# A fused attention and quantised-MLP layer: the batch loop unrolled, the later batches normalised inside it, and the weights unpacked in 16 bits

**Profile.** The page is one execution under the profiler, slowest core; times in us unless marked ns, Lnnn a source line. Parts: engine busy times, 40 slices in busy tenths (PEclk is TensorE's granted clock), DMA queues, the critical chain, the costliest instruction groups (busy, mean ns, idle before and its releaser), DMA issues.

```text
span 1353.4 us, 27550 instructions
## 1 busy us (share of the span) xinstructions
PE 1166.7 (86%) x8368; PEld 856.6 (63%) x8368; DVE 869.7 (64%) x2662; ACT 734.3 (54%) x1502; POOL 552.8 (41%) x611
## 2 busy tenths in 40 slices
PE   1233799999999899899999799899998899999997
PEld 1222686576667786576667686566666786676666
DVE  6897497575744497575744497575833587575733
ACT  1222346666674446666674446666673446666673
POOL 4353254434243263434243263434343364434333
PEclk9555899999999999999999999999999999999999
DMA  8344621322011621312011611312011611312011
GB/s 178 111 156 147 200 63 49 92 60 56 25 41 49 183 53 49 92 59 56 25 41 49 186 49 51 100 49 56 25 41 49 201 35 56 95 48 56 25 41 63
DMA packets 87222, 103.42 MB, mean 76 GB/s; under 512 B 13088, under 2 KB 75040, under 8 KB 87072
## 3 DMA queue, kind: packets, MB, share of 16 engines
q1 hardware_dynamic: 72352, 86.86, 22.0%
q10 hardware_dynamic: 14720, 14.68, 3.6%
HBM read 52.89 MB, written 48.24 MB: 75 GB/s over the span
## 4 chain that ended last, share of the span: by engine, by line
PE 56%; issue 14%; DVE 8%; DMA 6%; ACT 2%; POOL 2%; SPq 1%; DVEq 0%; ACTq 0%; POOLq 0%
PE bank L885 17%; PE bank L953 10%; PE bank L939 9%; PE bank L986 9%; PE bank L920 8%; DMA QS<-qk_parts 3%; PE bank L905 2%; DMA QS<-MT 2%; DVE MX L797 1%; DVE A L845 1%; DVE A L856 1%; DVE MX L800 1%; PE bank L912 1%; PE bank L929 1%; POOL A L688 1%
## 5 line engine op out<-in xcount | busy, mean ns | idle before, releaser
L729 ACT ACTIVATE PR<-bank 128x512 f32<-128x512 f32 (+3 forms) x768 | 357.0, 493 | 275.1 <-PE bank L939 270.6
L800 DVE CUSTOM_DVE_ANT_0 junk<-bank,causal 128x128 bf16<-128x128 f32 (+3 forms) x512 | 244.4, 485 | 95.9 <-issue 90.8
L688 POOL TENSOR_TENSOR A<-A,U 128x512 f32<-128x512 f32 x128 | 163.9, 1280 | 337.6 <-DVE A L856 337.6
L920 PE MATMUL bank<-KS,QS 96*128 96x512 bf16 (+3 forms) x768 | 240.2, 336 | 37.1 <-DMA QS<-qk_parts 19.7
L986 PE MATMUL bank<-WD,HI 128*128 128x256 f32 x1024 | 251.2, 312 | 15.9 <-POOL LO L692 15.9
L939 PE MATMUL bank<-QS,KS 99*128 99x512 bf16 (+3 forms) x768 | 242.1, 336 | 8.8 <-DMA QS<-MT 4.6
L885 PE MATMUL bank<-xT,WU 128*128 128x256 f32 x1536 | 247.5, 300 | 0.0
L885 PE MATMUL bank<-xT,WG 128*128 128x256 f32 x1536 | 244.5, 299 | 0.0
L885 PEld LDWEIGHTS bank<-xT,WG 128*128 128x128 f32 x1536 | 205.6, 190 | 24.6 <-issue 18.9
L797 DVE TENSOR_REDUCE MX<-bank 128x1 f32<-128x512 f32 x256 | 176.0, 688 | 69.1 <-PE bank L920 68.0
L885 PEld LDWEIGHTS bank<-xT,WU 128*128 128x128 f32 x1536 | 207.2, 191 | 20.7 <-issue 10.7
(11 more groups left out here) (86 smaller groups left out, 1275.8 us busy)
## 6 DMA issues: line engine op xcount, KB each, us to landing
KS<-qk_parts SPq DMA_DIRECT2D x32, 384.0 KB, 6.4
QS<-qk_parts SPq DMA_DIRECT2D x32, 384.0 KB, 7.2
xn_parts<-XS SPq DMA_DIRECT2D x20, 512.0 KB, 5.6
xT<-xn_parts ACTq DMA_DIRECT2D x20, 512.0 KB, 3.9
head_outputs<-OD SPq DMA_DIRECT2D x32, 256.0 KB, 2.1
qk_parts<-PR SPq DMA_DIRECT2D x16, 384.0 KB, 2.6
qk_parts<-PT SPq DMA_DIRECT2D x16, 384.0 KB, 2.6
X<-in_L_attn_encodings SPq DMA_DIRECT2D x4, 1024.0 KB, 17.4
```

Of the source, the lines that this page charges most:

```text
L688: nc.gpsimd.tensor_tensor(A[:, i % 2, :], A[:, i % 2, :], U[:], ALU.mult).then_inc(product, 1)
L729: nc.scalar.activation(PR[:, t % 2, h, 0:512 - off], wbank[use % 2][:, 0:512 - off], ACT.Exp, scale=0.25).then_inc(w_free, 1)
L800: nc.vector.tensor_tensor_reduce(out=junk[:, use % 2, 0:w], in0=bank[:, 0:w], in1=causal[:, 512 - w:], scale=1.0, scalar=LOWEST, op0=ALU.a ...
L920: last = nc.tensor.matmul(dst[:, 0:k1 - k0], QS[0:KS_ROWS, g % 2, h, qb * P:(qb + 1) * P], KS[0:KS_ROWS, g % 2, h, k0:k1], start=True, sto ...
```

**Old kernel.**

| what | before |
|---|---|
| median of 3 runs | 1357.98 us (1357.39 to 1360.83) |
| span of the profiled execution | 1353.4 us |
| busy: PE (matmul) | 1166.7 us, 86% |
| busy: VectorE / ScalarE / GpSimd | 869.7 / 734.3 / 552.8 us |
| chain that ended last, by engine | PE 56%, issue 14%, DVE 8%, DMA 6% |

**Computes.**

```python
def _layernorm(x, axis=-1, eps=1e-05):
    m = jnp.mean(x, axis=axis, keepdims=True)
    v = jnp.var(x, axis=axis, keepdims=True)
    return (x - m) / jnp.sqrt(v + eps)

def dequant_nvfp4(W_packed, scales, block=32):      # W_packed int32, one byte of two codes in each
    N = W_packed.shape[0]
    low = W_packed & 15
    high = W_packed >> 4 & 15
    idx = jnp.stack([low, high], axis=-1).reshape(N, -1)
    vals = NVFP4_LUT[idx]                           # 0 .5 1 1.5 2 3 4 6 and their negatives
    K = vals.shape[1]
    return (vals.reshape(N, K // block, block) * scales[:, :, None]).reshape(N, K)
...
xn = _layernorm(x)
qkv = xn @ w_attn + b_attn                          # 256 -> 768
attn = softmax(causal(q @ k.T / 4)) @ v             # per batch and head
gate, up = xn @ Wg.T, xn @ Wu.T                     # 256 -> 2048
out = x + (attn @ w_proj + b_proj) + (gelu(gate) * up) @ Wd.T
```

**Modification.**

- The loop over the batches becomes a Python loop: the steps of the four batches follow each other in the program, and every wait is on a constant. What carried the loop is gone: the first increments of all semaphores, the small "carrier" transfers and GpSimd additions, and VectorE's `tick` memsets (one of them ahead of each masked row maximum).
- The setup block normalises batch 0 alone, in two halves, straight into `xT` (which now lives from the start), so that the four transfers that filled `xT` at the start of the second block are gone. The transfers of the other batches' tokens into the setup are gone as well.
- Batches 1 to 3 are normalised in the pass before theirs, in four units of 256 tokens with three steps each: `ln_load` (a transfer), `ln_stats` (VectorE) and `ln_turn` (four TensorE transposes into `vbank`, a ScalarE copy, a VectorE subtraction, a store). The refills now wait for those stores and come later in the body.
- The root of the variance is taken by VectorE with a bit trick and three Newton steps (12 linked small instructions), and no longer by ScalarE's Sqrt, a reciprocal and one Newton step.
- Unpacking a chunk: VectorE works on 16-bit words with five instructions (mask, shift-or, sign, magnitude, or) in the place of four 32-bit ones; GpSimd's two 32-bit additions are gone, and GpSimd does the multiplication with the scales that VectorE did.

```diff
+    for _ in range(3):                      # inverse_root, all on VectorE, each step linked
+        step(nc.vector.scalar_tensor_tensor(out=work, in0=out, scalar=-0.5, in1=out, op0=ALU.mult, op1=ALU.mult))
+        step(nc.vector.tensor_tensor(work, work, var, ALU.mult))
+        step(nc.vector.scalar_tensor_tensor(out=out, in0=work, scalar=1.5, in1=out, op0=ALU.add, op1=ALU.mult))
...
+    ORDER = ("codes", 0), ("codes", 1), ("norm", 0), ("low", 0), ("codes", 2), ("norm", 1), ("attn", 0), *(
+        s for c in range(1, NC) for s in (("low", c), ("codes", c + 2)) if s[1] < NC)
...
-                    for i, (shift, mask) in enumerate(((2, 0x1C), (4, 0x80), (6, 0x1C00), (8, 0x8000))):
-                        last = nc.vector.tensor_scalar(CODE[:, c % 2, i, :], PK[:, c % 2, :], shift, mask,
-                                                       ALU.logical_shift_left, ALU.bitwise_and)
+                    nc.vector.tensor_scalar(BYTE[:, c % 2, :], code16, 0xFF, None, ALU.bitwise_and).then_inc(spread, 1)
+                    dve.wait_ge(spread, c + 1)
+                    link(nc.vector.scalar_tensor_tensor(out=BOTH[:, c % 2, :], in0=BYTE[:, c % 2, :], scalar=4,
+                                                        in1=BYTE[:, c % 2, :], op0=ALU.logical_shift_left,
+                                                        op1=ALU.bitwise_or))
...
-                    nc.gpsimd.tensor_tensor(code[:, 0:2, :], code[:, 0:2, :], code[:, 2:4, :], ALU.add).then_inc(pairs_joined, 1)
-                    pool.wait_ge(pairs_joined, c + 1)
-                    nc.gpsimd.tensor_tensor(code[:, 0, :], code[:, 0, :], code[:, 1, :], ALU.add).then_inc(codes_joined, 1)
+                nc.gpsimd.tensor_tensor(WF[:, c % 2, :].rearrange("p (b w) -> p b w", w=BLK),
+                                        CODE[:, c % 2, :].bitcast(fp8).rearrange("p (b w) -> p b w", w=BLK),
+                                        scale, ALU.mult).then_inc(wf_ready, 1)
...
+NORM_STEPS = ("ln_load", "ln_stats", "ln_turn")
+NORM_AT = ((0, 40), (1, 12), (1, 36), (2, 12))      # group of heads, place in its list of steps
-REFILL_AFTER = 88
+REFILL_AFTER = 96
...
-        def wait(eng, s, b, per, k):
-            eng.wait_ge(s, b * per + (max(k, 0) + 1))
+        def wait(eng, s, count):
+            if count > 0:
+                eng.wait_ge(s, count)
...
-            with dve.Fori(0, B) as b:
-                for s in STEPS:
+            for b in range(B):
+                for s in STEPS[b]:
...
-                            nc.vector.memset(tick[:, use % 2:use % 2 + 1], 0.0)
...
+                    elif s[0] == "ln_stats":
+                        wait(dve, ln_loaded[u % 2], (b * 2 + u // 2 + 1) * 16)
+                        for t in range(2):
+                            last = nc.vector.bn_stats(stats[:, t, :], tile[:, t, :])
+                        link(last)
+                        for t in range(2):
+                            last = nc.vector.bn_aggr(mv[:, t, :], stats[:, t, :])
+                        link(last)
+                        inverse_root(nc, link, rs[:, 0, :], rs[:, 1, :], mv[:, :, 1])
+                        for t in range(2):
+                            nc.vector.tensor_scalar(tile[:, t, :], tile[:, t, :], mv[:, t, 0:1], rs[:, 0, t:t + 1],
+                                                    ALU.subtract, ALU.mult).then_inc(ln_ready, 1)
+                    elif s[0] == "ln_turn":
+                        wait(dve, ln_hi, b * NU + u + 1)
+                        nc.vector.tensor_tensor(PX[:, 1, :], vbank[vring[(b, ("ln_turn", u))] % 2][:, :],
+                                                PX[:, 0, :].bitcast(f32), ALU.subtract).then_inc(v_free, 1)
...
-            for u in range(NU):
-                fill(u, 0)
```

More of the change, by code:

```diff
@@ L117, in sequence_steps @@
             own[5 * GH + HEADS_AT + n].append((name, g, 0))
+        if b < B - 1:
+            for u, (at_group, at) in enumerate(NORM_AT):
+                if at_group == g:
+                    for n, name in enumerate(NORM_STEPS):
+                        own[at + n].append((name, u))
         if g < NG - 1:
@@ L178, in build @@
 def build(nc, x_in, w_attn, b_attn, w_proj, b_proj, gate_w, gate_s, up_w, up_s, down_w, down_s, out):
[L179 to L184, removed]
+    STEPS = [sequence_steps(b) for b in range(B)]
+    vring = {u: n for n, u in enumerate((b, u) for b in range(B) for u in STEPS[b]
+                                        if u[0] in ("qk", "v", "scores", "max_rows", "project", "ln_turn"))}
+    wring = {u: n for n, u in enumerate((b, u) for b in range(B) for u in STEPS[b] if u[0] == "weights")}
     top = ExitStack()
@@ L211, in build, with inverse_root @@
         o_dram = nc.dram_tensor("head_outputs", (NG, P, S), f32, kind="Internal").ap()
-        xn_dram = nc.dram_tensor("xn_parts", (B + 1, NU, P, 2, KT, UNIT), f32, kind="Internal").ap()
+        xn_dram = nc.dram_tensor("xn_parts", (B, NU, P, 2, KT, UNIT), f32, kind="Internal").ap()
+        xT = sb("xT", [P, 2, KT, S], f32r)
         setup_phase(nc, sem, sb, banks, locals())
         main_phase(nc, sem, sb, banks, locals(), STEPS, vring, wring)
[L220 to L237, removed]
+def inverse_root(nc, step, out, work, var):
+    step(nc.vector.tensor_scalar(var, var, EPS, None, ALU.add))
+    step(nc.vector.tensor_scalar(work.bitcast(i32), var.bitcast(i32), 1, None, ALU.logical_shift_right))
+    step(nc.vector.tensor_scalar(out.bitcast(i32), work.bitcast(i32), -1.0, float(0x5F375A00), ALU.mult, ALU.add))
+    for _ in range(3):
+        step(nc.vector.scalar_tensor_tensor(out=work, in0=out, scalar=-0.5, in1=out, op0=ALU.mult, op1=ALU.mult))
+        step(nc.vector.tensor_tensor(work, work, var, ALU.mult))
+        step(nc.vector.scalar_tensor_tensor(out=out, in0=work, scalar=1.5, in1=out, op0=ALU.add, op1=ALU.mult))
@@ L258, in setup_phase @@
         WT = sb("WT", [P, KT, 3 * H], f32, own)
-        x_loaded = [sem(f"x_loaded{b}", own) for b in range(B)]
+        x_loaded = [sem(f"x_loaded{i}", own) for i in range(2)]
         wa_loaded, wp_loaded, bias_loaded, sc_loaded = (sem(n, own) for n in ("wa_loaded", "wp_loaded", "bias_loaded", "sc_loaded"))
[L262 to L270, removed]
+        bias_ordered = sem("bias_ordered", own)
+        pk_loaded = [sem(f"pk_loaded{i}", own) for i in range(3)]
+        consts_made, scales_made = sem("consts_made", own), sem("scales_made", own)
+        dve_step, xn_ready = sem("dve_step", own), sem("xn_ready", own)
+        xt_full, x_hi = sem("xt_full", own), sem("x_hi", own)
+        wa_hi, spread, codes_ready, wf_ready, wt_full, w_hi, w_lo = (
+            sem(n, own) for n in ("wa_hi", "spread", "codes_ready", "wf_ready", "wt_full", "w_hi", "w_lo"))
         block = own.enter_context(nc.Block())
@@ L301, in load_packed @@
             def load_packed(c):
-                dst = PK[:, c % 2, :]
+                dst = PK[:, c % 3, :]
                 if c < 8:
                     dst = dst.rearrange("p (i w) -> p i w", w=P)
-                sp.dma_start(dst, packed(c)).then_inc(pk_loaded[c % 2], 16)
+                sp.dma_start(dst, packed(c)).then_inc(pk_loaded[c % 3], 16)
             load_packed(0)
[L308 to L327, removed]
@@ L339, in _ @@
-            for u in range(NU):
-                sp.dma_start(xn_dram[B, u], XS[:, 1, :, :, (u % 2) * UNIT:(u % 2 + 1) * UNIT].bitcast(f32)).then_inc(spare_stored, 16)
+            sp.dma_start(SC[:, 0, :].rearrange("p (t s) -> p t s", s=8),
+                         T["gate_s"].rearrange("(t p) s -> p t s", p=P)).then_inc(sc_loaded, 16)
+            for i in range(2):
+                sp.dma_start(X[:, 4 * i:4 * i + 4, :],
+                             T["x_in"][0].rearrange("(t p) h -> p t h", p=P)[:, 4 * i:4 * i + 4, :]).then_inc(x_loaded[i], 16)
@@ new lines, in _ @@
+            for m in range(4):
+                sp.dma_start(T["bqk_dram"][m].rearrange("(r h) -> r h", h=8),
+                             T["b_attn"][m * P:(m + 1) * P].rearrange("(h r) -> r h", h=8),
+                             allow_slow_non_contiguous=True).then_inc(bias_ordered, 16)
+            sp.dma_start(T["bv"][:], T["b_attn"][2 * H:3 * H].partition_broadcast(P)).then_inc(bias_loaded, 16)
+            sp.dma_start(T["bp"][:], T["b_proj"].partition_broadcast(P)).then_inc(bias_loaded, 16)
@@ L341, in _ @@
+            sp.dma_start(WP[:], T["w_proj"].rearrange("(k p) n -> p k n", p=P)).then_inc(wp_loaded, 16)
+            for c in range(3, NC):
+                sp.wait_ge(spread, c - 2)
+                load_packed(c)
             sp.wait_ge(bias_ordered, 64)
@@ L355, in _ @@
                                     pattern=[[-1, P]], channel_multiplier=1).then_inc(consts_made, 1)
[L356 to L365, removed]
-                    nc.gpsimd.tensor_tensor(code[:, 0:2, :], code[:, 0:2, :], code[:, 2:4, :], ALU.add).then_inc(pairs_joined, 1)
-                    pool.wait_ge(pairs_joined, c + 1)
```

(156 more changed lines are left out.)

306 lines of the change are left out of this document (143 added, 163 removed).

**Effect.** The edit cost 1.8% of the run time.

The changed kernel takes 1382.91 us (median of 4 runs, 1378.22 to 1383.84) against 1357.68 us for the kernel before (4 runs): ratio 1.0183, 95% interval 1.0152 to 1.0214. It is slower by 25 us, where 63 us less was forecast. The profiled execution took 1382.44 us, its span is 1380.5 us.

The account below looks back on a forecast made before the run. VectorE was taken to set the pace in the setup, TensorE in the four passes. 1358 less 52 (setup) less a net 11 (38 saved in the passes against 27 for normalisation) gave 1295 us, range 1268 to 1320.

Parts of the forecast that it names:

- The setup: Before the first qk matmul: fewer normalisations, no wait for packed weights and cheaper chunks end it about 52 us sooner, near 86 us.
- Constant waits, the lost memsets and the lost turns of the loop: In the four passes: little more than 8 us a pass and some 2 at each turn saved, 38 us in all.
- The normalisation in three passes: In three passes: four VectorE units of some 5 us holding up scores, plus TensorE transposes, cost 9 us a pass, 27 us.
- The way to the other side: In three passes: units stop TensorE throughout, refills come late, 3 x 25 us lost; setup saves 20 us; 1375 us; slower 0.03.
- Its other half, refills that come too late: In the passes: refills come too late for the next pass, named beside the unit stops in the 1375 us case.

**Why the prediction was wrong.**

The main cause of the slower kernel: each of the twelve units of normalisation puts a chain of some 4.2 us of linked VectorE instructions into VectorE's queue at a place where TensorE needs VectorE to go on, so TensorE stands. It stood 49.9 us at the units' transposes, and ran slower behind the stops (a granted clock of 0.50 for 4 us behind one of 5.08 us). With the normalisation and the refills left out of the passes the kernel took 1301.82 us and not 1382.91: it costs 81 us, more than the 47 us that the shorter setup brings.

- The setup was forecast to end about 52 us sooner, with 4.3 us for a chunk of weights in the place of 5.92. It ended 47.4 us sooner, with 3.99 us a chunk. That step held. What it missed were 7.16 us of waiting for the scales, since the first chunk waits for all of them and the last are behind the tokens, and one 16-bit VectorE instruction that took 6.25 us and ended with GpSimd's clearing of a buffer (one case; no run tests that link).
- Constant waits, the lost memsets and the lost turns of the loop were forecast to give 38 us, 8 us a pass and some 2 us at each turn. This step failed. With the loop of the kernel before written out and nothing else changed, the ratio was 0.9959 (0.9936 to 0.9982), 3 us. The lost memsets add next to nothing: without memsets, normalisation and refills the four passes took 1212.1 us, those of the kernel before 1215.5. The 0.18 us of issue time ahead of each row maximum were read as a cost of register waits and memsets. With constant waits alone they stayed (97.0 us, where 90.8 us had stood), and without the memsets VectorE waited as long for TensorE's scores (95.1 us). "Issue" on an engine that isn't the bottleneck was slack under another name here.
- The normalisation in three passes was forecast to cost 9 us a pass, 27 us. This is the step that turned the sign: it cost 81 us, three times that. The length of a unit was about right (5 us forecast, 4.2 us of chain measured). Wrong was that TensorE would get past most of it. It takes its steps in a fixed order, and two banks in turn hold what VectorE must read; with the chain in VectorE's queue it gets no further than the next step that needs one. Putting the transposes four places later changed nothing (1382.93 us): the wait went from the transposes (49.9 to 8.1 us) mostly to the scores that need a bank freed by VectorE (8.7 to 39.6 us). The length of the chain counts in full: six small instructions fewer in each unit took 13 us from the time. And the place counts: in the last group of heads, where no row maxima are left, and with their steps further apart, the same units cost 33 us less (1349.48 us).
- The fall of the clock behind a stop was not in the forecast at all. With 14 matmuls that compute nothing put ahead of each unit's wait the kernel took 1361.43 us, 21 us less, the useful work starting no sooner. The profiles give the parts of the loss: in its first three passes the changed kernel has TensorE idle for 50.0 us more than with the normalisation left out, and busy for 26.8 us more. 8 us of these are the transposes (12 units, 0.66 us at the full clock); the other 19 us fit the lower granted clock (0.95 to 0.96, not 0.98 to 0.99).
- The way to the other side that the forecast named, every unit stopping TensorE for its whole length, 3 x 25 us, is what happened (27.5, 23.0 and 22.0 us more in the three passes). A slower kernel was given 3 chances in 100, far too few. That the size fits is partly luck: the stops are some 17 us a pass, the rest is the slower clock and the transposes. And its 1375 us came near the measured 1382.91 because two errors nearly cancel: it kept 38 us for the loop, of which 3 came, and gave the setup 20 us, where 47 came. Its other half, refills that come too late, was not seen: the profile shows no wait of TensorE for a refill.

The small instructions of the root are dear for what they do: each works on 128 x 2 values, takes 0.16 us, and the next starts 0.2 us after it. The Trainium skill, in "VectorE: DVE Perf Modes", section "The TRN2 errata — SBUF-src ops pay a fixed extra latency per instruction", says that such a fixed cost is paid by each instruction, so that small tiles pay it again and again; the trace agrees, a Newton step on two columns taking 0.16 us where an instruction of the same engine on 256 columns takes 0.41 us.

**What to carry to other kernels.**

Work that is moved under a busy engine isn't hidden because the engine that does it has idle time: ask at which place of its queue it will stand, and what the bottleneck needs from that queue next; a chain of linked small instructions is as long as the sum of its links. Price such a move by the stop of the bottleneck and by the clock behind the stop, not by the work alone. Issue time in front of an instruction is worth removing only where that engine ends the wait of another.

**What the runs showed of the hardware.**

- Behind a stop of TensorE of 5.08 us the granted clock was 0.50 (1.2 GHz) for 4 us of dense work, 0.69 in the 2 us after it, and 1.00 ahead of the stop. With 3.47 us of matmuls in the stop, 1.67 us of idle time left, it stayed at 1.00. The Trainium skill, in "TensorE: Matmul & The Clock Gate", section "What's actually happening", says that the gate follows how busy the engine has been recently; the trace agrees, and puts a price on it here, some 20 us for twelve stops.
- A VectorE instruction on 128 x 512 16-bit values, 0.29 us elsewhere, took 6.25 us while a 7.08 us memset ran on GpSimd, and ended 0.15 us behind it (59.17 and 59.02 us). The instruction before it, a scalar_tensor_tensor on as many values that began under the same memset at 52.20 us, took its usual 0.69 us.
